# Triangle output stages: mean taken out by centred weights, biases by a matmul of their own

## The diff under test

The output weights get a part that takes a token's mean out of the product, so that tokens are multiplied by their scale alone. The bias row is spread over 32 rows of SBUF, and one matmul with ones (32 rows, 128 columns of weights, 512 moving columns) writes it to the output bank before the four projections add to it. The shift and its wait go on the output side. In layer 3 VectorE normalises one token of eight where it did two; ScalarE takes the other.

```diff
-DVE_TOKENS = {..., (3, 0): 2, (3, 1): 2}
+DVE_TOKENS = {..., (3, 0): 2, (3, 1): 1}
 def scale_weights(q, tmp):
     dve.tensor_scalar(tmp[:, 0:PROJ], wfold[:, q, 0:PROJ], nrm_d[:, q, 0:1], None, ALU.mult)
-    dve.tensor_scalar(tmp[:, PROJ:], wfold[:, q, PROJ:], nrm_d[:, q, 1:2], None, ALU.mult).then_inc(s_fold, 1)
+    dve.tensor_scalar(tmp[:, PROJ:PROJ + C], wfold[:, q, PROJ:], nrm[:, q, 2:3], -1.0, ALU.mult, ALU.mult)
+    dve.tensor_scalar(tmp[:, PROJ + C:], wfold[:, q, PROJ:], nrm[:, q, 3:4], None, ALU.mult).then_inc(s_fold, 1)
 ...
 def fold_biases(q, bank, tmp, steps):
-    dve.tensor_tensor(tmp, ps[:, bank, 0:PROJ + C], wbias[:, q, :], ALU.add).then_inc(s_fold, 1)
+    dve.tensor_tensor(tmp[:, 0:PROJ], ps[:, bank, 0:PROJ], wbias[:, q, 0:PROJ], ALU.add)
+    dve.tensor_tensor(wbias[:, q, PROJ:], ps[:, bank, PROJ + C:FOLD], wbias[:, q, PROJ:], ALU.add)
+    dve.tensor_copy(tmp[:, PROJ:PROJ + C], ps[:, bank, PROJ:PROJ + C]).then_inc(s_fold, 1)
 ...
 def output_weights(q):
+    dve.tensor_scalar(tokens(bias_row), wbias[0:BIAS_ROWS, q, PROJ:].unsqueeze(1).to_broadcast([BIAS_ROWS, U, C]),
+                      1.0 / BIAS_ROWS, None, ALU.mult).then_inc(w_step, 1)
 ...
 def layer_norm(l, side, dst, lead, big=()):
-    return [(lead + 1, ...ln_moments...), (lead, at(ln_shift)),
+    return [(lead + 1, ...ln_moments...),
             (lead + 1, at(ln_var)), ...
 # normalise, output side: VectorE, then ScalarE (both wait for rstd_ready in place of shift_step)
-    dve.tensor_scalar(dst..., src(u), small(b, RSTD)[:, u:u + 1], small(b, SHIFT)[:, u:u + 1], ALU.mult, ALU.add)
+    dve.tensor_scalar(to, src(u), rstd, None, ALU.mult)
-    act.activation(dst..., src, ACT.Identity, scale=ln_s[:, b, RSTD, u:u + 1], bias=ln_s[:, b, SHIFT, u:u + 1])
+    act.activation(to, pairs[...], ACT.Copy, scale=rstd)
 # the move of a turned tile, output side
-    act.activation(xnT[:, b, :], ps[:, T_BANK + b, :], ACT.Copy, bias=1.0 / ROOT_C)
+    act.activation(xnT[:, b, :], ps[:, T_BANK + b, :], ACT.Copy, bias=0.0)
 def project_out(l, t, b):
+    wait_free(pe, prod_ready, x_base(l) + t - 1)
+    pe.matmul(ps[:, b, :], ones[0:BIAS_ROWS, :], bias_row, start=True, stop=False, skip_group_check=True)
     pe.wait_ge(xnT_ready, tr_base(l, 1) + t + 1)
-    wait_free(pe, prod_ready, x_base(l) + t - 1)
     for k in range(PAIRS):
         last = pe.matmul(ps[:, b, k * P:(k + 1) * P], xnT[:, b, k * P:(k + 1) * P],
-                         w_out, start=True, stop=True)
+                         w_out, start=False, stop=k == PAIRS - 1, skip_group_check=True)
```

More of the change, by code:

```diff
@@ L47 @@
 PROJ = 5 * C
+FOLD = PROJ + 2 * C
+BIAS_ROWS = 32
 BLK = 8
@@ L67 @@
 X_LOADS, RES_LOADS, X_STORES = (1, 2, 1, 1), (2, 3, 0, 2), (2, 1, 1, 1)
-DVE_TOKENS = {(0, 0): 3, (0, 1): 1, (1, 0): 3, (1, 1): 1, (2, 0): 1, (3, 0): 2, (3, 1): 2}
+DVE_TOKENS = {(0, 0): 3, (0, 1): 1, (1, 0): 3, (1, 1): 1, (2, 0): 1, (3, 0): 2, (3, 1): 1}
 def pipeline(eng, stages, n=TILES, t0=0):
@@ L130, in build @@
         sig = part(work, 6144, U * 3 * C)
-        fold_ein = part(work, 6144, PROJ + C)
+        fold_ein = part(work, 6144, FOLD)
         w_out = work[:, 10368:10368 + 2 * C]
+        bias_row = work[0:BIAS_ROWS, 10496:10496 + ROW]
         b_rows = work[:, 0:B_SLOTS * BLK * N].rearrange("p (b s k n) -> p b s k n", b=B_SLOTS, s=2, k=BLK // 2)
@@ L165, in build @@
         w_rest = wide[:, 33152:33152 + 640]
-        fold_tmp = part(wide, 33792, PROJ + C)
+        fold_tmp = part(wide, 33792, FOLD)
         x_kept = wide[:, 18432:18432 + KEPT * ROW].rearrange("p (t f) -> p t f", t=KEPT)
@@ L632, in fold_biases @@
                 dve.wait_ge(s_fold_pe, q + 1)
-                dve.tensor_tensor(tmp, ps[:, bank, 0:PROJ + C], wbias[:, q, :], ALU.add).then_inc(s_fold, 1)
+                dve.tensor_tensor(tmp[:, 0:PROJ], ps[:, bank, 0:PROJ], wbias[:, q, 0:PROJ], ALU.add)
+                dve.tensor_tensor(wbias[:, q, PROJ:], ps[:, bank, PROJ + C:FOLD], wbias[:, q, PROJ:], ALU.add)
+                dve.tensor_copy(tmp[:, PROJ:PROJ + C], ps[:, bank, PROJ:PROJ + C]).then_inc(s_fold, 1)
                 dve.wait_ge(s_fold, steps)
-                dve.scalar_tensor_tensor(out=wfold[:, q, :], in0=tmp, scalar=ROOT_C / C, in1=wfold[:, q, :],
+                dve.scalar_tensor_tensor(out=wfold[:, q, :], in0=tmp[:, 0:PROJ + C], scalar=ROOT_C / C, in1=wfold[:, q, :],
                                          op0=ALU.mult, op1=ALU.add).then_inc(s_fold, 1)
@@ L793, in output_weights @@
                     rows = slice(C * h, C * h + C)
-                    last = dve.tensor_copy(w_out[rows, C * h:C * h + C], wfold[rows, q, PROJ:PROJ + C])
-                last.then_inc(w_step, 1)
+                    dve.tensor_copy(w_out[rows, C * h:C * h + C], wfold[rows, q, PROJ:PROJ + C])
+                dve.tensor_scalar(tokens(bias_row), wbias[0:BIAS_ROWS, q, PROJ:].unsqueeze(1).to_broadcast([BIAS_ROWS, U, C]),
+                                  1.0 / BIAS_ROWS, None, ALU.mult).then_inc(w_step, 1)
             def ln_moments(l, side, t, b, r):
@@ L810, in ln_var, with ln_shift @@
                 dve.tensor_scalar(small(b, VAR), of_stats(b, 2), C * LN_EPS, None, ALU.add).then_inc(var_ready, 1)
[L812 to L816, removed]
+            def ln_shift(l, t, b):
+                dve.wait_ge(rstd_ready, tr_base(l, 0) + t + 1)
+                wait_free(dve, xn_act, tr_base(l, 0) + t - 1)
                 dve.scalar_tensor_tensor(out=small(b, SHIFT), in0=of_stats(b, 1), scalar=-1.0, in1=small(b, RSTD),
@@ L823, in normalise @@
                 src = ln_source(side, t, r)
-                dve.wait_ge(shift_step, n + 1)
+                if side == 0:
+                    dve.wait_ge(shift_step, input_base(l) + t + 1)
+                else:
+                    dve.wait_ge(rstd_ready, n + 1)
                 if l in TRIANGLES:
@@ L827, in normalise @@
                 for u in range(DVE_TOKENS[l, side]):
-                    last = dve.tensor_scalar(dst[:, r % dst.shape[1], u * C:(u + 1) * C], src(u), small(b, RSTD)[:, u:u + 1],
-                                             small(b, SHIFT)[:, u:u + 1], ALU.mult, ALU.add)
+                    to, rstd = dst[:, r % dst.shape[1], u * C:(u + 1) * C], small(b, RSTD)[:, u:u + 1]
+                    if side == 0:
+                        last = dve.tensor_scalar(to, src(u), rstd, small(b, SHIFT)[:, u:u + 1], ALU.mult, ALU.add)
+                    else:
+                        last = dve.tensor_scalar(to, src(u), rstd, None, ALU.mult)
                 last.then_inc(xn_ready, 1)
@@ L835, in layer_norm @@
                 at = lambda f: lambda t, b: f(l, side, t, b)
-                return [(lead + 1, lambda t, b, r: ln_moments(l, side, t, b, r), RING), (lead, at(ln_shift)),
+                return [(lead + 1, lambda t, b, r: ln_moments(l, side, t, b, r), RING),
                         (lead + 1, at(ln_var)), *big[:1],
@@ L1011, in _ @@
                                    (0, lambda t, b: store_pair(l, 0, t, b)),
-                                   (2, lambda t, b: ln_shift(l, 0, t, b)),
+                                   (2, lambda t, b: ln_shift(l, t, b)),
                                    (3, lambda t, b: ln_var(l, 0, t, b)),
@@ L1066, in apart, with evacuate_xnT @@
                 act.sem_inc(s_apart, 1)
-            def evacuate_xnT(m, t, b, free_sem, free_value):
+            def evacuate_xnT(m, t, b, free_sem, free_value, added):
                 act.wait_ge(xnT_psum, m + 1)
@@ L1071, in evacuate_xnT @@
                     wait_free(act, free_sem, free_value)
-                act.activation(xnT[:, b, :], ps[:, T_BANK + b, :], ACT.Copy, bias=1.0 / ROOT_C).then_inc(xnT_ready, 1)
+                act.activation(xnT[:, b, :], ps[:, T_BANK + b, :], ACT.Copy, bias=added).then_inc(xnT_ready, 1)
             HALF_ONE, HALF_TWO, BOTH = (0,), (1,), (0, 1)
@@ L1079, in normalise @@
                 if 0 in halves:
-                    act.wait_ge(shift_step, n + 1)
+                    if side == 0:
+                        act.wait_ge(shift_step, input_base(l) + t + 1)
+                    else:
+                        act.wait_ge(rstd_ready, n + 1)
                     dst_used(t)
@@ L1086, in normalise @@
                 for u in range(first if 0 in halves else middle, U if 1 in halves else middle):
+                    to, rstd = dst[:, r % dst.shape[1], u * C:(u + 1) * C], ln_s[:, b, RSTD, u:u + 1]
                     if side == 0:
-                        src = normed[:, r, u * C:(u + 1) * C]
+                        last = act.activation(to, normed[:, r, u * C:(u + 1) * C], ACT.Identity, scale=rstd, bias=ln_s[:, b, SHIFT, u:u + 1])
                     else:
-                        src = pairs[:, 0, :, bass.ds(t * U + u, 1)].rearrange("p c o -> p (c o)")
-                    last = act.activation(dst[:, r % dst.shape[1], u * C:(u + 1) * C], src, ACT.Identity,
-                                          scale=ln_s[:, b, RSTD, u:u + 1], bias=ln_s[:, b, SHIFT, u:u + 1])
```

(7 more changed lines are left out.)

## The computation

```python
def layer_norm(x, w, b):
    m = jnp.mean(x, axis=-1, keepdims=True)
    v = jnp.mean(jnp.square(x - m), axis=-1, keepdims=True)
    return (x - m) * jax.lax.rsqrt(v + EPS) * w + b
...
out = jnp.einsum('bkjd,bkid->bijd', left, right)
out = layer_norm(out, ton_w, ton_b)
out = jnp.einsum('bijh,dh->bijd', out, out_w) + out_b
return out * out_gate          # and x = x + this, in each triangle layer
```

## Baseline

| What | Value |
|---|---|
| Time, median of 3 runs | 1729.5 us (1727.93 to 1732.51) |
| The profiled execution | 1732.6 us, span 1730.8 us |
| Mean granted TensorE clock | 0.893 |
| Busy PE / DVE / ACT / POOL | 1190.5 / 1359.7 / 1133.3 / 868.4 us |
| Shift, VectorE L817, 128x8 | 216 instructions, median 161 ns |
| Per-token scale and shift, ScalarE L1091 | 720 on the output side, median 491 ns; 576 on the input side, median 428 ns |
| Power on GpSimd, L513 | 216 instructions, mean 1682 ns |
| ScalarE move of a turned tile, L1073 | 216 instructions, median 597 ns |

### Profiler output for the unedited kernel

How to read it: one execution, slowest core, us unless ns; L and a number is a source line. 1 busy time by engine, 2 the same in 40 slices (tenths; PEclk the granted TensorE clock), 3 DMA queues, 4 the chain that set the end, 5 groups by cost and what they waited for, 6 DMA issues and landing times.

```text
span 1730.8 us, 29949 instructions
## 1 busy us (share of the span) xinstructions
PE 1190.5 (69%) x9360; PEld 755.9 (44%) x9360; DVE 1359.7 (79%) x4087; ACT 1133.3 (65%) x2644; POOL 868.4 (50%) x591
## 2 busy tenths in 40 slices
PE   0588877545688887555998466667667577769665
PEld 0233366444333476444776133333333233338654
DVE  6888724998888725888999899999997777751688
ACT  0588824994688715993343677777774588851698
POOL 0799702552999503542555034444445777820454
PEclk9999998995899997885999589999988799999679
DMA  7245362875455363884443134444446334343477
GB/s 263 78 118 122 92 147 86 241 222 143 101 119 120 89 151 109 237 210 126 103 115 80 22 92 110 111 98 112 109 98 137 89 101 107 98 107 90 163 245 249
DMA packets 408782, 225.48 MB, mean 130 GB/s; under 512 B 343408, under 2 KB 343728, under 8 KB 408624
## 3 DMA queue, kind: packets, MB, share of 16 engines
q1 hardware_dynamic: 270192, 185.81, 39.2%
q10 hardware_dynamic: 138432, 37.76, 9.3%
HBM read 114.97 MB, written 66.06 MB: 105 GB/s over the span
## 4 chain that ended last, share of the span: by engine, by line
issue 27%; DVE 24%; POOL 21%; ACT 17%; PE 9%; DMA 2%; SPq 0%; POOLq 0%; DVEq 0%; ACTq 0%
ACT work L1091 12%; POOL ln_s L513 7%; DVE stats L801 5%; PE ps L1330 5%; POOL work L505 5%; POOL work L519 4%; POOL work L483 3%; ACT work L1073 3%; PE ps L1242 2%; DVE pairs L859 2%; POOL pairs L550 2%; ACT work L1104 2%; DVE stats L885 2%; DVE work L654 1%; DVE pairs L932 1%
## 5 line engine op out<-in xcount | busy, mean ns | idle before, releaser
L513 POOL TENSOR_TENSOR ln_s<-ln_s,half_power 128x8 f32<-128x8 f32 x216 | 363.2, 1682 | 439.6 <-DVE ln_s L810 306.2
L1255 PE MATMUL ps<-wfold,work 64*128 64x320 f32 x1728 | 341.2, 486 | 99.7 <-DVE pairs L859 52.2
L1091 ACT ACTIVATE work<-pairs,ln_s 128x64 f32<-128x64 f32 x720 | 290.8, 496 | 17.9 <-DVE ln_s L817 17.9
L1091 ACT ACTIVATE work<-work,ln_s 128x64 f32<-128x64 f32 x576 | 212.4, 430 | 126.3 <-DVE ln_s L817 126.3
L1255 PEld LDWEIGHTS ps<-wfold,work 64*128 64x128 f32 x1728 | 138.1, 189 | 271.3 <-DVE pairs L859 132.9
L1330 PE MATMUL ps<-work 128*128 128x128 f32 x864 | 160.8, 343 | 134.8 <-ACT work L1073 130.8
L859 DVE TENSOR_TENSOR pairs<-ps,work 128x256 f32<-128x256 f32 x288 | 169.0, 597 | 63.5 <-ACT work L1104 58.6
L1330 PEld LDWEIGHTS ps<-work 128*128 128x128 f32 x864 | 136.2, 240 | 167.3 <-ACT work L1073 167.3
L1104 ACT ACTIVATE work<-ps 128x384 f32<-128x384 f32 x432 | 194.4, 476 | 4.9 <-PE ps L1255 3.8
L1242 PE MATMUL ps<-ident,work 128*128 128x128 f32 x864 | 158.3, 313 | 45.1 <-ACT work L1091 28.8
L1073 ACT ACTIVATE work<-ps 128x512 f32<-128x512 f32 x216 | 128.7, 596 | 71.9 <-PE ps L1242 71.9
(11 more groups left out here) (156 smaller groups left out, 2366.9 us busy)
## 6 DMA issues: line engine op xcount, KB each, us to landing
work<-x_mid SPq DMA_DIRECT2D x144, 256.0 KB, 2.8
gate_dram<-work ACTq DMA_DIRECT2D x108, 256.0 KB, 2.8
work<-gate_dram SPq DMA_DIRECT2D x108, 256.0 KB, 3.3
work<-in_x_in SPq DMA_DIRECT2D x72, 256.0 KB, 2.8
work<-x_nat SPq DMA_DIRECT2D x144, 128.0 KB, 3.0
pairs<-in_x_in SPq DMA_DIRECT2D x4, 2304.0 KB, 19.0
work<-pairs SPq DMA_DIRECT2D x96, 96.0 KB, 3.0
work<-pairs ACTq DMA_DIRECT2D x96, 96.0 KB, 3.1
```

Of the source, the lines that this page charges most:

```text
L513: pool.tensor_tensor(ln_s[:, b, RSTD, :], ln_s[:, b, VAR, :], half_power[:, 0:U], ALU.pow)\
L1091: last = act.activation(dst[:, r % dst.shape[1], u * C:(u + 1) * C], src, ACT.Identity, scale=ln_s[:, b, RSTD, u:u + 1], bias=ln_s[:, b, S ...
L1255: last = pe.matmul(ps[:, PAIR_BANKS[n % 3] + odd, 0:PROJ], xnT[rows, b, pair * P:(pair + 1) * P], wfold[rows, q, 0:PROJ], start=True, stop ...
```

## Measured

The edit saved 1.7% of the run time.

The kernel after takes 1701.88 us (median of 4 executions, 1698.59 to 1703.6), beside 1728.72 us for the kernel before in the same measurement: a ratio of 0.9826, 95% interval 0.9801 to 0.9852. The forecast was 1705.5 us, between 1690 and 1727.

What follows compares the result with a forecast made beforehand. Bounds: ScalarE at full clock, VectorE on group-moment tiles, TensorE's loop at half clock. Layers 0 and 1 at 8 to 10 us each plus layer 3's 12, less 2 and 4, gave 24 us: 1705.5 us, likely 1690 to 1727.

Steps and rivals of the forecast that it cites:

- At full clock ScalarE bounds, at half clock TensorE's own loop does: Output stages: ScalarE never idle at full clock, about 3.2 us a layer 0 tile; TensorE's loop gives 3.61 us at half.
- The three terms that were given for 3.61 us: Half-clock output tile on TensorE: projections 2.07 us, transposes about 1.06, gap waiting for ScalarE's move 0.69.
- The cheaper token instruction saves an estimated 0.065 us: ScalarE's token instructions, output side: 0.065 us less each, about 0.45 us a tile in layers 0 and 1.
- In layer 3 the seventh token spends this, the full-clock pace stays near 2.8 us: Layer 3 output tiles: ScalarE's saving goes on its seventh token, so full-clock pace stays near 2.8 us.
- 12 were forecast: Layer 3 output stage: about 15 half-clock tiles going from 3.61 to 2.8 us, saving 12 us.
- Tiles with group moments gain the shift, about 0.15 us: Layers 0 and 1 from tile 9: VectorE bounds, so only its removed shift is gained, 27 tiles by 0.15 us.
- the 8 to 10 forecast for each: Layers 0 and 1: 9 tiles by 0.45, 27 by 0.15, plus fewer half-clock tiles, 8 to 10 us each.
- The added matmul costs 1.1 us, fits the gap at full clock and makes 4.9 us of a half-clock tile: TensorE, output tiles: 1.1 us fits the 1.6 us gap; at half clock 2.1 us against 0.69, about 4.9 a tile.
- TensorE is then never idle and the clock comes up within a few tiles: Output stages at half clock: matmul leaves TensorE no idle time; clock rises within a few tiles, mostly stays up.
- 2 us for extra set-up, 4 us for tiles still at half clock: Deductions from the summed gains of the output stages: 2 us extra set-up, 4 us remaining half-clock tiles.
- Slower, if the clock stays at half as often as before: Output stages: some 39 tiles pay 1.2 us each, 47 us against 10 gained, giving 1766 us; chance of slower 0.11.
- the two failed steps: Layer 3's full-clock pace staying near 2.8 us; layers 0 and 1 group-moment tiles gaining about 0.15 us each.

## Looking back

### Why the time came out near the forecast, and which steps of it missed

**The main cause.** The kernel became 1.7% faster (ratio 0.9826) above all because ScalarE's per-token instruction on the output side no longer reads a bias from a tile: it went from 491 to 390 ns, and from about 0.39 to 0.30 us start to start. With that operand alone put back the kernel took 1736.97 us, ratio 1.0061 to the kernel before, and layer 3's output stage went from 90.6 to 112.5 us. (The instruction's function went along, from Copy back to Identity; the two were not parted.) The matmul for the biases, added alone to the kernel before, gave 0.9993. Everything but the matmul, a kernel that leaves the output bias out of its result, gave 0.9877 (interval 0.9845 to 0.9908), and the whole change, timed beside it, 0.9831 (0.9805 to 0.9858). So without the cheaper instruction nothing of the gain is left. The matmul adds about a quarter by these ratios, but the intervals overlap, and its share is not settled.

The two act on one path. At full clock ScalarE bounded the tiles without group moments (the moments of the new x that VectorE takes in layers 0 and 1 from tile 9 on). With the matmul alone the clock was full but ScalarE then held layer 3 at 2.81 us a tile; with the matmul left out of the kernel after a tile could run in 2.54 us, but in its two profiled executions 8 and 9 tiles of layer 1, and in one of them 9 of layer 3 too, ran at half clock at 3.68 us. With both, layer 3 runs at 2.58 us from its second tile on. The ratios to the kernel before (the lower row's left one from another measurement than the two on the right, each beside its own runs of before; the right column also lacks VectorE's shift and has one more token on ScalarE in layer 3):

| | bias operand read | no bias operand |
|---|---|---|
| no matmul | 1 (before) | 0.9877 |
| with matmul | 0.9993 | 0.9831 (after) |

**Point by point.**

- *At full clock ScalarE bounds, at half clock TensorE's own loop does.* Right. In layer 3 before, twelve tiles took 3.61 us and the rest 2.78 us on average, the latter with ScalarE at 10.00 of 10. The three terms that were given for 3.61 us (2.07, 1.06 and 0.69) add up to 3.82: the records of two pieces overlap by 0.2 us, the projections' 2.07 us being 1.87 us to the start of the transposes.
- *The cheaper token instruction saves an estimated 0.065 us.* Right in kind, too small: the duration fell by 0.10 us, as did the start-to-start time. The Trainium skill, "ScalarE: Activation LUTs", section "What ACT_TABLE_LOAD costs", puts each operand read from a [128,1] pointer at about 93 ns. The trace agrees with it: 491 to 390 ns here, and from 390 to 483 ns, 93 ns, when a column of ones is read as bias.
- *In layer 3 the seventh token spends this, the full-clock pace stays near 2.8 us.* This step failed. Seven instructions now take 2.17 us where six took 2.44, so ScalarE's tile became shorter in spite of the extra token, and the pace is 2.58 us, bound by TensorE (1.05 + 1.09 + 0.44 us back to back, by the chain's pieces). The stage gained 16.8 us where 12 were forecast; about 4.6 us of it is this (23 tiles by 0.20), 12.4 us the twelve half-clock tiles going from 3.61 to 2.58. The forecast had 15 half-clock tiles; twelve going to its 2.8 us would have given only 9.7 us.
- *Tiles with group moments gain the shift, about 0.15 us.* This step failed too. They went from 3.27 to 3.21 us. With the shift put back they still took 3.21 us and the kernel 1702.72 us: the shift had filled VectorE's wait between a tile's last moments and its variance. The 0.06 us fit VectorE's one token, which with one operand less holds the engine 0.18 us instead of 0.24 (to the start of the next instruction). That takes about 2.4 us from each layer's forecast (27 tiles by 0.09). Layer 1 still gained 8.4 us, within the 8 to 10 forecast for each; layer 0 gained 3.6 us. Before, it had two half-clock tiles at its start where layer 1 had six, so it had less to gain there, and in the profiled execution of the kernel after it had four at 4.86 us further on, as told below.
- *The added matmul costs 1.1 us, fits the gap at full clock and makes 4.9 us of a half-clock tile.* Right: 1.05 us, no gap left in layer 3, and 4.86 us for a tile at half clock. Leaving it out saved 0.04 us a tile in layer 3 at full clock (2.58 to 2.54).
- *TensorE is then never idle and the clock comes up within a few tiles.* Right for layer 3: one tile instead of twelve. Not so quick everywhere: in layer 0, after a pause of 3.75 us in which TensorE waited for VectorE, four tiles ran at half clock in one of the two profiled executions of the kernel after, 19.4 us without a gap; at the start of layers 0 and 1 it was one to three. And the forecast took the clock for half of the gain, about 12 of 24 us in layer 3 alone. It had counted half-clock tiles in one execution of the kernel before (1732.6 us at a clock of 0.893), and others of the same kernel ran at 0.914 in 1719.16 us. With the matmul alone layer 3's stage did fall from 107.4 to 100.3 us between the profiled executions, but over all of them the clock alone is worth nothing clear (0.9993) as long as ScalarE keeps its operand.
- *2 us for extra set-up, 4 us for tiles still at half clock.* The set-up did not show: outside the output stages the kernel after was 1.6 us shorter. Together the 6 us came out about right, since layers 0 and 1 together gained 12.1 us where 16 to 20 less these 6 leaves 10 to 14.
- *Slower, if the clock stays at half as often as before,* did not happen in any profiled execution with the matmul.

That the sum came within 4 us of the measured time is in part luck: the two failed steps have opposite signs. The gain forecast for layer 3 was about 5 us too small, and that for the tiles with group moments about 5 us too large.

**What stays open.** The ten executions with the matmul alone fall in two groups, about 1723 us at a clock of 0.925 and about 1736 us at 0.91; only one of the first group was profiled, so where the second loses its time was not seen, and the ratio near 1 owes much to these four. The kernel before varies in the same way: among 19 executions 1719.16 us at a clock of 0.914 and 1735.31 us at 0.888. The choice of one VectorE token instead of two in layer 3 was not tried by itself, nor was the new function of ScalarE's instruction, nor the end of ScalarE's own wait for the shift. The matmul's share of the gain would need more executions.

### What to carry to other kernels

Where an engine runs many short instructions, count the operands that each reads, and not only the elements: here one bias operand of the 720 ScalarE instructions on the output side was worth more than the work that the change took off VectorE. Before giving a removed instruction its full price, look at what the next one waits for; the one here lay in its neighbour's wait and cost nothing that could be measured. A filler on an idle TensorE gave nothing clear here as long as the next engine in line was the bound at full clock. And look at several executions before pricing the end of a mode such as half clock: the kernel before ran at mean clocks from 0.888 to 0.916, and the forecast rested on one execution at 0.893.

### What the runs showed of the hardware

The same loop ran at either clock for a long time. Without the matmul TensorE waited 0.78 us for ScalarE's move in each half-clock tile of 3.68 us, and the granted clock was 0.50, the 1.2 GHz level, for all 28 us of the window in layer 1 (busy 21.76 us). In layer 3 of the kernel before, with a wait of 0.69 us in each tile, twelve tiles passed so, about 43 us. In layer 3 without the matmul the clock was 1.00, the 2.4 GHz level, for all 80 us of a window in which TensorE was busy only 49.11 us. With the matmul in the wait's place TensorE had no gap at half clock, and the clock rose after one to four tiles of 4.86 us. The longest such stretch, in layer 0 of the kernel after, followed a wait of 3.75 us for VectorE; the granted clock was 0.94 over 370 to 375 us and 0.50 over 375 to 380 us. Of the rows below, the first two are of the matmul with ones in the first and the second of the four tiles, and the last is of the tile in which the clock came up:

```profile
375.26 2.07 PE L1344 MATMUL ps<-work,ones 32*128 32x512 f32 x2 [3.75 <-DVE work L885]
...
380.11 2.07 PE L1344 MATMUL ps<-work,ones 32*128 32x512 f32 x2
...
394.69 1.17 PE L1344 MATMUL ps<-work,ones 32*128 32x512 f32 x2
```

The Trainium skill, "TensorE: Matmul & The Clock Gate", section "What's actually happening", has the throttled level as the default and says that "activity releases the throttle". That the clock rose after gapless tiles agrees with that; why it took one such tile in one place and four in another, and why the loop with the small wait stayed down in some executions and not in others, no run here shows. It matters for measuring: the kernel without the matmul varied by 22 and 19 us between executions of one program, the kernel before by 16 us, and so did the one with the matmul alone; the kernel after varied by 5 and 12 us.
